# Shorter chunks of adj^T: 1280 words a partition in the body and 1024 and 512 in the tail, instead of 2048

## The chip, the cores and the metric

The kernel runs on the eight cores of one Trainium2 chip, each on its own 1250 rows of the output, with no exchange between them. The metric is the device time of the slowest core in microseconds (us). One profiled execution of the kernel before stands behind every row shown here; it was taken on its slowest core, core 3.

## The reference

x is 10000 x 128, adj is 10000 x 10000, everything float32.

```
h = item_feat @ W_item.T + b_item
b = x @ W_user.T + b_user
r = relu(adj @ h + b)
out = layernorm(x + r)          (over the 128 columns, eps 1e-5)
```

adj is what has to be read: 1250 rows x 10000 columns x 4 bytes, 50 MB for each core.

## The kernel before

**Layout.** The host hands each core adj^T of its rows, cut so that the 10000 item rows lie on the 128 partitions. A block is 128 items by the core's 1250 rows, so 1250 words (fp32) on each partition; there are 78 of them and a rest of 16 items. Four blocks make a group. `lay_out_units` makes 87 units, the pieces in which the engines work: in the body (17 groups) a unit is one block with all 1250 rows; in the tail (the last four groups) the rows are cut into three ranges of 498, 496 and 256 rows, and a unit is two blocks of one range, so 996, 992 or 512 words. Units 63 to 70 are the first range of the tail, 71 to 78 the second, 79 to 86 the third.

**The ring.** All of adj^T passes through one buffer in SBUF, `raw`, of 20000 words a partition (`LAP`). It is gone through five times (laps 0 to 4); lap 4 is the tail. Independently of the units, `lay_out_chunks` cuts each lap into chunks, the pieces in which SyncE's queue (SP) loads it: one DMA of 128 rows, a row being the chunk's words of one partition. A unit waits for every chunk that it shares words with (`CHUNKS_OF_UNIT`), and a chunk may be issued when the units of the lap before that lie in its place have been read (`RAW_BEFORE`), and when the chunk that used the same semaphore 16 chunks earlier has been read (`LOADS`, `FIRST_UNIT_OF_CHUNK`). SP issues chunks and pieces of item_feat (`items`) in program order in one queue; the items pieces stand ahead of the chunk at which the next groups begin.

**The work on a unit u.** ScalarE (ACT) copies the unit to fp32r as `adj_hi` (`split`, L485); VectorE (DVE) subtracts that from the raw words to give `adj_lo` (`rest`, L545) and by this frees the raw words for SP; TensorE (PE) adds h_lo*adj_hi, h_hi*adj_hi and h_hi*adj_lo into the three accumulators (`sum_unit`, L417), nine matmuls for a body unit and six for a tail unit. `adj_hi` and `adj_lo` are rings of 7500 words, so ACT is at most some six units ahead of PE. Beside it runs the h of a group four groups ahead: PE (`h_of`, L396), DVE (`h_add`, L529), ACT (`h_split`, L474), DVE (`h_rest`, L537).

**The end.** When a range is summed, DVE adds b and takes the maximum with x (`residual`, L553), PE subtracts the mean of each row by a matmul with a centring matrix (`centre_rows`, L438), ACT takes the squares and the root (`spread`, L491, L496), DVE scales (`normalise`, L561, L566) and SP stores. For the first two ranges this is put in between the units of the next range; for the last it stands at the end of the program.

All order on an engine is program order; nothing is rescheduled.

Of the kernel before, what the change touches and what calls it, by code (L numbers as in the profile page):

```python
# [53 lines left out]
LINE = 64  # L54
LAP_BLOCKS = 16
LAP = LAP_BLOCKS * ROWS
PIECE = 2048

BODY_UNIT = 1
TAIL_UNIT = 2  # L60
# [40 lines left out]
def cut(at, end, sizes):  # L101

    cuts = []
    while at < end:
        size = min(sizes[min(len(cuts), len(sizes) - 1)], end - at)
        if end - at - size < PIECE // 4:
            size = min(end - at, PIECE + PIECE // 4) if len(cuts) >= len(sizes) - 1 else size
        cuts.append((at, size))
        at += size
    return cuts  # L110


def lay_out_chunks():

    chunks, dram = [], 0

    def add(lap, at, words, parts):
        nonlocal dram
        pitch = -(-words // LINE) * LINE
        chunks.append(Chunk(lap, at, words, parts, pitch, dram))  # L120
        dram += parts * pitch

    add(0, UNITS[0].at, ROWS, REST)
    for lap in range(LAPS):
        end = max(u.at + u.words for u in UNITS[1:] if u.lap == lap)
        if lap == 0:
            cuts = cut(0, end, [1280, 1280, PIECE])
        elif lap < TAIL_LAP:
            cuts = cut(0, end, [PIECE])
        else:  # L130
            cuts, at = [], 0
            for s, (_, rows) in enumerate(RANGES):
                n = rows * TAIL_GROUPS * GROUP_BLOCKS
                last = s == len(RANGES) - 1
                cuts += cut(at, at + n, [1024, 1024, 1024, 512, 512] if last else [PIECE])
                at += n
        for at, words in cuts:
            add(lap, at, words, P)
    return chunks, dram


CHUNKS, ADJ_WORDS = lay_out_chunks()


# [502 lines left out]
```

## Time and profile before

| | |
|---|---|
| median of 3 runs | 185.9 us (185.21 to 186.14) |
| the profiled execution, its time | 186.13 us |
| its span on core 3, first to last instruction | 184.6 us |
| spans of the eight cores | 183.0 to 184.6 us |
| mean granted TensorE clock of the cores | 0.984 to 1.000 of full |
| DMA queue q1, share of 16 engines | 92.0% |
| PE, PE weight load, DVE, ACT busy | 172.8, 144.5, 141.3, 111.2 us |

Time and span differ by 1.5 us, which lies around the instructions. Busy time of an engine is the time in which it ran an instruction; a matmul's end is modelled, so PE busy is not PE at its peak rate. The share of the DMA engines is the time that packets were under way in them, whatever they waited for.

### The profile page before, as it was taken

How to read it: one execution, taken by the hardware profiler on the slowest of the kernel's cores; microseconds unless marked ns; L12 is line 12 of the kernel's file. 1: busy time of each engine (PE TensorE's matmuls, PEld its weight loads, DVE VectorE, ACT ScalarE, POOL GpSimd, SP SyncE). 2: the span in 40 equal slices, each digit the busy share in tenths (PEclk: the TensorE clock that was granted, in tenths of full speed). 3: DMA queues.
4: the chain of work that ended last, by engine and by line, in shares of the span. 5: the costliest groups of instructions: out<-in, count | busy, mean ns of one | idle time of the engine just before them, and what ended most of it. 6: DMA issues, size and time to landing. Idle time of an engine off the chain costs nothing.

```text
span 184.6 us, 2383 instructions; the slowest of 8 cores (183.0 to 184.6 us)
## 1 busy us (share of the span) xinstructions
PE 172.8 (94%) x900; PEld 144.5 (78%) x900; DVE 141.3 (77%) x145; ACT 111.2 (60%) x135; POOL 1.1 (1%) x8
## 2 busy tenths in 40 slices
PE   5899999986999999999999999997999999999981
PEld 1688878864878888888888788885888887688980
DVE  0478497946749779797789788885989986899861
ACT  3363474528566766567284846645775766698821
POOL 2000000000000000000000000000000000000000
PEclk9999999998799999999999999999999999999999
DMA  5999999999999999999999999999999999999210
GB/s 93 284 308 334 328 353 339 342 334 356 329 336 341 341 354 325 338 312 311 359 328 314 336 347 357 343 332 350 339 339 340 321 342 341 336 334 313 81 55 28
DMA packets 10866, 56.74 MB, mean 307 GB/s; under 512 B 1142, under 2 KB 2648, under 8 KB 5736
## 3 DMA queue, kind: packets, MB, share of 16 engines
q1 hardware_dynamic: 10856, 56.60, 92.0%
q8 instruction: 7, 0.11, 0.3%
q14 instruction: 3, 0.02, 0.1%
HBM read 55.96 MB, written 0.64 MB: 307 GB/s over the span
## 4 chain that ended last, share of the span: by engine, by line
PE 46%; DMA 45%; ACT 3%; DVE 3%; SPq 1%; issue 1%
DMA raw<-adj_t 43%; PE acc L417 39%; PE ps_h L396 5%; DMA items<-item_t 3%; ACT adj_hi L485 2%; DVE adj_lo L545 2%; PE ps_y L438 1%; PE acc L429 1%; SPq L326 0%; DVE h_sum L529 0%; ACT squares L491 0%; DVE y L553 0%; DVE o L566 0%; SPq L338 0%; SPq L341 0%
## 5 line engine op out<-in xcount | busy, mean ns | idle before, releaser
L545 DVE TENSOR_TENSOR adj_lo<-raw,adj_hi 128x1250 fp32r<-128x1250 f32 (+4 forms) x87 | 113.1, 1335 | 16.4 <-ACT adj_hi L485 16.1
L485 ACT CAST adj_hi<-raw 128x1250 fp32r<-128x1250 f32 (+4 forms) x87 | 96.0, 1139 | 48.5 <-DMA raw<-adj_t 48.3
L417 PE MATMUL acc<-adj_hi,h_lo 128*128 128x496 f32 (+3 forms) x237 | 63.2, 370 | 3.4 <-ACT adj_hi L485 3.2
L417 PE MATMUL acc<-adj_lo,h_hi 128*128 128x496 f32 (+3 forms) x237 | 62.1, 366 | 0.2
L417 PE MATMUL acc<-adj_hi,h_hi 128*128 128x496 f32 (+3 forms) x237 | 60.8, 360 | 0.0
L417 PEld LDWEIGHTS acc<-adj_hi,h_lo 128*128 128x128 f32 (+1 forms) x237 | 40.7, 195 | 10.8 <-issue 5.6
L417 PEld LDWEIGHTS acc<-adj_lo,h_hi 128*128 128x128 f32 (+1 forms) x237 | 40.6, 195 | 9.5 <-DVE adj_lo L545 3.8
L417 PEld LDWEIGHTS acc<-adj_hi,h_hi 128*128 128x128 f32 (+1 forms) x237 | 40.9, 194 | 6.2
L529 DVE TENSOR_TENSOR h_sum<-ps_h,item_side 128x512 f32<-128x512 f32 (+2 forms) x21 | 13.8, 656 | 16.7 <-PE ps_h L396 16.7
L396 PE MATMUL ps_h<-item_side,items 128*128 128x128 f32 (+1 forms) x158 | 23.7, 299 | 2.1 <-DMA items<-item_t 2.1
L396 PEld LDWEIGHTS ps_h<-item_side,items 128*128 128x128 f32 (+1 forms) x158 | 21.2, 207 | 5.2 <-issue 2.9
L474 ACT CAST h_hi<-h_sum 128x512 fp32r<-128x512 f32 (+2 forms) x21 | 12.4, 591 | 16.5 <-DVE h_sum L529 16.5
L537 DVE TENSOR_TENSOR h_lo<-h_sum,h_hi 128x512 fp32r<-128x512 f32 (+2 forms) x21 | 13.7, 654 | 2.9 <-ACT h_hi L474 2.9
L491 ACT ACTIVATE squares<-ps_y 128x128 f32<-128x128 f32 (+2 forms) x10 | 2.6, 276 | 4.5 <-PE ps_y L438 4.5
L438 PE MATMUL ps_y<-centre,y 128*128 128x128 f32 (+2 forms) x20 | 2.9, 281 | 0.7 <-DVE y L553 0.7
L445 PE MATMUL ps_y<-warm 128*128 128x512 bf16 x5 | 2.3, 629 | 1.2 <-DVE warm L569 1.2
L438 PEld LDWEIGHTS ps_y<-centre,y 128*128 128x128 f32 (+2 forms) x20 | 2.4, 188 | 1.3 <-issue 1.3
L553 DVE SCALAR_TENSOR_TENSOR y<-acc,user_side 128x498 f32<-128x498 f32 (+2 forms) x3 | 1.9, 649 | 1.9 <-PE acc L417 1.9
L429 PE MATMUL acc<-user_side,w_user_res 128*128 128x498 f32 (+2 forms) x6 | 2.3, 512 | 0.0
L445 PEld LDWEIGHTS ps_y<-warm 128*128 128x128 bf16 x5 | 0.6, 135 | 2.0 <-DVE warm L569 1.2
L561 DVE RECIPROCAL rstd<-std 128x3 f32<-128x3 f32 (+3 forms) x5 | 0.6, 154 | 2.0 <-ACT std L496 2.0
L491 ACT ACTIVATION_READ_ACCUMULATOR squares<-ps_y 128x1 f32 (+2 forms) x10 | 2.0, 205 | 0.0
(16 smaller groups left out, 7.8 us busy)
## 6 DMA issues: line engine op xcount, KB each, us to landing
raw<-adj_t SPq DMA_DIRECT2D x39, 1024.0 KB, 25.9
items<-item_t SPq DMA_DIRECT2D x8, 512.0 KB, 24.7
raw<-adj_t SPq DMA_DIRECT2D x2, 784.0 KB, 27.8
raw<-adj_t SPq DMA_DIRECT2D x3, 512.0 KB, 23.9
raw<-adj_t SPq DMA_DIRECT2D x2, 640.0 KB, 7.5
raw<-adj_t SPq DMA_DIRECT2D x1, 1183.0 KB, 28.5
raw<-adj_t SPq DMA_DIRECT2D x1, 927.0 KB, 29.0
raw<-adj_t SPq DMA_DIRECT2D x1, 912.0 KB, 23.9
```

The lines of the kernel that those rows point to most:

```text
L396: last = nc.tensor.matmul(ps_h[g % 2][0:parts, b, :], items[:, i % ITEM_SLOTS, at:at + parts], w_item_t, start=True, stop=True)
L417: last = nc.tensor.matmul(acc[s][:, 0:rows], weights[0:unit.parts, h_slot, unit.b0 + b, :], moving[0:unit.parts, at:at + rows], start=not ...
L429: nc.tensor.matmul(acc[s][:, 0:rows], w_user_res[:, :], x_t[:, first:first + rows], start=False, stop=False)
L438: last = nc.tensor.matmul(ps_y[s][0:n, q // P, :], y[:, at:at + n], centre[:, :], start=True, stop=True)
L445: nc.tensor.matmul(ps_y[0][:, :, :], warm[:, 0:P], warm[:, :], start=True, stop=True)
L474: nc.scalar.copy(h_hi[0:parts, g % H_SLOTS, 0:blocks, :], h_sum[0:parts, g % H_SUM_SLOTS, 0:blocks, :]).then_inc(h_hi_ready, 1)
L485: nc.scalar.copy(split_of(adj_hi, u), raw_of(UNITS[u])).then_inc(hi_ready, 1)
L491: last = nc.scalar.activation(squares[0:n, q // P, :], ps_y[s][0:n, q // P, :], ACT.Square, accum_out=sum_sq[0:n, s, q // P:q // P + 1])
L529: nc.vector.tensor_tensor(h_sum[0:parts, g % H_SUM_SLOTS, 0:blocks, :], ps_h[g % 2][0:parts, 0:blocks, :], bias, ALU.add).then_inc(h_sum_r ...
L537: nc.vector.tensor_tensor(h_lo[0:parts, g % H_SLOTS, 0:blocks, :], h_sum[0:parts, g % H_SUM_SLOTS, 0:blocks, :], h_hi[0:parts, g % H_SLOTS ...
L545: nc.vector.tensor_tensor(split_of(adj_lo, u), raw_of(UNITS[u]), split_of(adj_hi, u).bitcast(FP32), ALU.subtract).then_inc(lo_ready, 1)
L553: nc.vector.scalar_tensor_tensor(out=y[:, first:first + rows], in0=acc[s][:, 0:rows], scalar=b_user_col, in1=x_t[:, first:first + rows], o ...
```

## The change

Three constants and lists are changed. In the body each lap is cut into chunks of 1280 words a partition (the first two chunks of lap 0 had that size already). In the tail the first two ranges are cut into chunks of 1024 words and the last into chunks of 512. The rule on the rest at an end (`PIECE // 4`, now 320 words) then leaves a chunk of 800 or 830 words at the end of laps 0 to 3. There are 87 chunks instead of 53, for 87 units; the words in DRAM, pads included, are 12,513,280 in both. Units, rings, semaphores and every instruction of the compute engines stay.

```
-PIECE = 2048
+PIECE = 1280
+TAIL_PIECE = 1024
...
         if lap == 0:
-            cuts = cut(0, end, [1280, 1280, PIECE])
+            cuts = cut(0, end, [PIECE])
...
                 last = s == len(RANGES) - 1
-                cuts += cut(at, at + n, [1024, 1024, 1024, 512, 512] if last else [PIECE])
+                cuts += cut(at, at + n, [TAIL_PIECE // 2 if last else TAIL_PIECE])
```

First place, ACT at group 14 of the body: the h_hi copy that ends group 13, then the copies of units 51, 52, 53 and 54, then the next h_hi. A name raw_loaded with a number is the semaphore of the chunk with that number modulo 16. Before (raw_loaded1, 2 and 3 are chunks 33, 34 and 35):

```order
L474 CAST h_hi<-h_sum 128x512 [waits unit_used,h_sum_ready]
L485 CAST adj_hi<-raw 128x1250 [waits unit_used,raw_loaded1]
L485 CAST adj_hi<-raw 128x1250 [waits unit_used,raw_loaded2]
L485 CAST adj_hi<-raw 128x1250 [waits unit_used]
L485 CAST adj_hi<-raw 128x1250 [waits unit_used,raw_loaded3]
L474 CAST h_hi<-h_sum 128x512 [waits unit_used,h_sum_ready]
```

With the change (raw_loaded3 to 6 are chunks 51 to 54; a line number is one higher for the same line):

```order
L475 CAST h_hi<-h_sum 128x512 [waits unit_used,h_sum_ready]
L486 CAST adj_hi<-raw 128x1250 [waits unit_used,raw_loaded3]
L486 CAST adj_hi<-raw 128x1250 [waits unit_used,raw_loaded4]
L486 CAST adj_hi<-raw 128x1250 [waits unit_used,raw_loaded5]
L486 CAST adj_hi<-raw 128x1250 [waits unit_used,raw_loaded6]
L475 CAST h_hi<-h_sum 128x512 [waits unit_used,h_sum_ready]
```

No instruction moved; each copy now waits for a chunk of its own. Unit 52 is words 5000 to 6250 of lap 3: it waited for chunk 34, words 6144 to 8192, and waits now for chunk 52, words 5120 to 6400.

Second place, SP from the last items piece to the last chunk, the whole tail. Before:

```order
L326 DMA items<-item_t 128x512
L338 DMA raw<-adj_t 128x2366
L338 DMA raw<-adj_t 128x2048 x3
L338 DMA raw<-adj_t 128x1824
L338 DMA raw<-adj_t 128x2048 x3
L338 DMA raw<-adj_t 128x1792
L338 DMA raw<-adj_t 128x1024 x3
L338 DMA raw<-adj_t 128x512 x2
```

With the change:

```order
L327 DMA items<-item_t 128x512
L339 DMA raw<-adj_t 128x1280 x2
L339 DMA raw<-adj_t 128x830
L339 DMA raw<-adj_t 128x1024 x7
L339 DMA raw<-adj_t 128x800
L339 DMA raw<-adj_t 128x1024 x7
L339 DMA raw<-adj_t 128x768
L339 DMA raw<-adj_t 128x512 x8
```

The same words come in the same order, the tail in 24 DMAs instead of 13. Unit 71 (words 7968 to 8960 of lap 4) waited for the chunk to word 10016 and waits now for the one to word 8992.

## Rows read from the trace of the kernel before

**Rows 1.** The page, parts 1 and 3: engines; DMA queue, packets, MB, share.
```profile
PE 172.8 (94%) x900; PEld 144.5 (78%) x900; DVE 141.3 (77%) x145; ACT 111.2 (60%) x135; POOL 1.1 (1%) x8
...
q1 hardware_dynamic: 10856, 56.60, 92.0%
```

**Rows 2.** Core 3 by stretches: last three numbers are PE clock, DMA share, GB/s.
```profile
8.00:10.00 2.00, 2.00 (x8) 1.60 (x8) 1.53 (x2) 0.44 (x1) 0.00 (x0) 1.00 1.02 333
10.00:14.00 4.00, 4.00 (x15) 3.31 (x14) 2.67 (x3) 2.89 (x3) 0.00 (x0) 1.00 1.01 306
88.00:125.00 37.00, 36.94 (x206) 31.64 (x205) 31.15 (x28) 21.68 (x21) 0.00 (x0) 1.00 1.00 340
125.00:160.00 35.00, 33.73 (x169) 27.50 (x168) 28.22 (x26) 23.45 (x24) 0.00 (x0) 1.00 1.00 340
...
168.00:170.00 2.00, 2.00 (x11) 1.66 (x10) 2.00 (x3) 1.68 (x3) 0.00 (x0) 1.00 0.97 311
175.00:180.00 5.00, 4.33 (x37) 4.16 (x37) 3.31 (x9) 1.52 (x10) 0.00 (x0) 1.00 0.18 51
```

**Rows 3.** The chain that ended last, in order of time: start us, us, what.
```profile
97.76 28.24 DMA raw<-adj_t
126.00 0.02 issue
126.03 1.24 ACT adj_hi L485
...
127.40 1.39 PE acc L417 x6
...
163.11 10.87 PE acc L417 x54
173.97 0.89 PE ps_y L438 x8
174.86 4.28 PE acc L417 x36
179.14 0.02 issue
179.16 0.49 DVE y L553
```

**Rows 4.** Timeline of ACT: start us, us, instruction, [idle before, what ended it].
```profile
122.04 1.24 ACT L485 CAST adj_hi<-raw 128x1250 fp32r<-128x1250 f32 x1 [1.13 <-DMA raw<-adj_t]
126.03 2.37 ACT L485 CAST adj_hi<-raw 128x1250 fp32r<-128x1250 f32 x2 [2.75 <-DMA raw<-adj_t]
...
156.02 1.95 ACT L485 CAST adj_hi<-raw 128x996 fp32r<-128x996 f32 x2 [1.19 <-DMA raw<-adj_t]
158.94 1.95 ACT L485 CAST adj_hi<-raw 128x992 fp32r<-128x992 f32 x2 [0.97 <-DMA raw<-adj_t]
...
167.47 1.95 ACT L485 CAST adj_hi<-raw 128x992 fp32r<-128x992 f32 x2 [0.35 <-DMA raw<-adj_t]
169.74 4.66 ACT L485 CAST adj_hi<-raw 128x512 fp32r<-128x512 f32 x8 [0.32 <-DMA raw<-adj_t]
```

**Rows 5.** Timeline of PE, around unit 52 and at unit 71.
```profile
125.43 0.74 PE L417 MATMUL acc<-adj_lo,h_hi 128*128 128x498 f32 x3
127.40 0.82 PE L417 MATMUL acc<-adj_hi,h_lo 128*128 128x498 f32 x3 [1.24 <-ACT adj_hi L485]
...
160.27 0.61 PE L417 MATMUL acc<-adj_hi,h_lo 128*128 128x496 f32 x2
```

**Rows 6.** DMA issues by size: count, KB each, median us from issue to landing.
```profile
raw<-adj_t SPq DMA_DIRECT2D x39, 1024.0 KB, 25.9
...
raw<-adj_t SPq DMA_DIRECT2D x2, 640.0 KB, 7.5
```

**Rows 7.** Timeline of SP's queue, the last six chunks.
```profile
143.93 9.42 SPq L338 DMA_DIRECT2D raw<-adj_t  x6
```

**Rows 8.** Core 4 by stretches, same columns as core 3.
```profile
8.00:10.00 2.00, 2.00 (x8) 1.67 (x7) 1.87 (x2) 0.10 (x1) 0.00 (x0) 1.00 1.05 287
10.00:14.00 4.00, 4.00 (x15) 3.24 (x14) 2.15 (x2) 2.89 (x3) 0.00 (x0) 1.00 1.02 331
168.00:170.00 2.00, 2.00 (x10) 1.54 (x9) 1.26 (x2) 1.89 (x3) 0.00 (x0) 1.00 0.97 326
```

## The prediction

> **What bounds the kernel now.** I read the engines' busy times first. PE is busy for 94% of the span and the load queue for 92% of the 16 DMA engines' time [rows 1], so either may be the bound, and the averages don't tell. The stretches tell more: from 88 to 160 us the DMA engines are under way all the time, at 340 GB/s [rows 2]. At that rate the 56.6 MB of the queue [rows 1] take 166 us, so little time is left in which loading could be faster without a higher rate. The chain that ended last shows how it hands over [rows 3]: DMA up to 126.00, one copy on ACT, and from 127.40 on only PE until 179.14, then the last residual, centring, root and store.
>
> PE in that chain is no proof that PE sets the pace. The timeline of ACT shows that chunks still paced the work until late: nearly every pair of units in the tail began with a wait for its chunk, as at 156.02 and 158.94, and still at 167.47 and 169.74, and the chunks landed about 2.9 to 3.1 us apart [rows 4]. PE began unit 71 at 160.27 [rows 5], right behind ACT's copy at 158.94. Only from there on is PE the slower one: ACT ends its last copy at 169.74 + 4.66 = 174.40 [rows 4], and PE's last matmul ends 4.7 us later, at 179.14 [rows 3].
>
> So the bytes set the time, plus a lag: how long landed words lie about before PE gets them. A chunk of 2048 words holds 1.6 body units or two tail units, so the first of them waits for words that belong to the second. The change attacks that lag and nothing else.
>
> **The change part by part.** The sum is made against the profiled execution's 186.13 us (span 184.6), which is 0.23 us above the median of 185.9.
>
> *The lag in the body.* It counts only at the last DMA wait, for what is won earlier is lost at the next one. Unit 52 needed 106 words of chunk 34, which landed at 126.03; chunk 33 had landed at 122.04 [rows 4]. At 340 GB/s a word of 128 partitions takes 1.5 ns. The new chunk ends 1792 words sooner, so it lands 2.7 us sooner, at 123.3. PE was then still at unit 51; it stood idle for 1.24 us before 127.40 [rows 5]. That idle time goes: gain 1.24 us at this place, and PE would be late next, not the chunk.
>
> *The lag in the tail.* That gain reaches the end only if the chunks of the tail come sooner too. Unit 71 needs words to 8992, not 10016: 1024 words, 1.5 us sooner than 158.94. So ACT copies it at about 157.4, and PE, which followed ACT by 160.27 - 158.94 = 1.33 us, could begin at 158.8, 1.5 us sooner. The two places allow 1.24 and 1.5 us; the smaller holds. Behind unit 71 PE had no DMA wait, and each later unit's chunk comes sooner as well. The extra work between the units (the centring of a range, the squares on ACT) is moved earlier with its data, and stays where it was in the order. I take 1.2 us, with bounds of 0.6 (if half of it is eaten by ACT's squares and DVE's residual, which then sit nearer to the units' copies) and 1.5.
>
> *The end.* From 179.14 on nothing depends on chunks. Zero.
>
> *The issues on SP.* 34 more DMAs. Chunks of 1 MB land 25.9 us after their issue although one lands every 3 us [rows 6, 4], so eight or nine lie in the queue. The last six issues, chunks 47 to 52, took until 143.93 + 9.42 = 153.35 [rows 7]; chunk 43 landed only at 156.02 [rows 4], so ten were outstanding, and the issues took far longer than an instruction: the queue seems to hold SP back at about ten. If it still holds ten, that is 6.5 MB or 19 us of cover in the body, and ten chunks of 512 words are 2.6 MB or 7.7 us at the end, while a new issue is needed every 0.77 us. Cost zero; if the cover went, each issue would have to be made up by its own time.
>
> *More packets.* One row of a chunk is one packet. 34 chunks more make 4352 more rows and 34 x 16 more completion writes: 306 more on each engine. The rows give a cost for one from both sides. Nearest in size are the two early chunks of 1280 words, issued at the start and landed after 7.5 us [rows 6], so under way in 8 to 10: core 3 had 333 GB/s there and 306 in the stretch behind it, where 2048-word chunks began; core 4 had 287 and then 331 [rows 2, 8]. They differ in sign: no cost can be seen. Far smaller ones, the 512-byte rows of the stores, ran at 51 / 0.18 = 283 GB/s for a fully busy set of engines in 175 to 180 [rows 2], so a row took 28.9 ns instead of the 24.1 ns that 340 GB/s would give: 4.8 ns more each, 1.5 us for 306. In 168 to 170 the 1024-word chunks and the first stores ran at 311 on core 3 and 326 on core 4 [rows 2, 8]: against 340 that is 18 and 8 ns for a row of 4096 bytes, 5.5 and 2.5 us for 306. Below nothing, a gain of half a microsecond can't be excluded, as core 3's first pair shows. I take zero, by the rows nearest in size; the bounds are -0.5 and +5.5 us.
>
> The Trainium skill puts a price on a packet (DMA: Bandwidth & Descriptors, "Why small descriptors are slow"): about three cycles each inside the engine. With the same page's 850 MHz that is 3.5 ns, an estimate of 1.1 us for 306, and the sum would come to 185.8 instead of 184.7.
>
> Sum: 186.13 - 1.2 = 184.9 for the profiled execution, and 185.9 - 1.2 = **184.7** for the median.
>
> **The rivals.** A measurement of this kernel can tell about 0.5% from no change, 0.93 us.
>
> *Slower: each packet costs engine time.* The DMA engines have share 1.00 [rows 2]; if that means that they themselves are full, rather than waiting for memory, 306 packets more push every landing back. It turns the sign at 1.2 / 306 = 3.9 ns, and is a measurable loss from (1.2 + 0.93) / 306 = 7 ns. At 8 ns (core 4's row) the time is 185.9 - 1.2 + 2.5 = 187.2, at 18 ns (core 3's) 190.2. For it: the lower rates in 168 to 170. Against it: that stretch carries the first range's stores too, and the 1280-word stretches show nothing. Chance 0.22.
>
> *No difference: the gain is eaten.* Packets at 1 to 7 ns, or a tail lag that stays since ACT and DVE are the late ones. At 4.8 ns the time is 185.9 - 1.2 + 1.5 = 186.2; with a gain of 0.6 it is 185.3. Chance 0.28.
>
> *Much slower: a fixed time for each transfer, not overlapped.* Chunk 48, of 1024 words, came 169.74 - 167.47 = 2.27 us after the one ahead of it [rows 4], where half of a 2048-word chunk's 3.0 would be 1.5. If the 0.77 us over were a price for each transfer, 34 would cost 26 us: 211 us. Against it: 0.25 MB of stores began in that stretch and take 0.75 us at 340 GB/s, which is the whole of it; and between 122.04 and 126.03 a half-megabyte items piece and a chunk landed, 1.57 MB in 3.99 us, 394 GB/s, with no price for the second transfer. Chance 0.05. The Trainium skill has this rule (DMA: Bandwidth & Descriptors, "Measured (HBM→SBUF, 128 partitions, SWDGE, issued from GpSimd)"): batch to 1 MiB or more for 75% of the peak. It speaks against the change, which goes from 1 MB to 640 KB; by that rule loading would slow down at once, and the trace, with its queue of ten, doesn't bear it out.
>
> That the change does not do what it says is excluded by the order: each unit's copy waits for its own chunk, and the bytes are the same.
>
> **How the numbers follow.** The forecast has 0.45. The range goes from 183.9 (gain 1.5, packets at -0.5) to 188.0 (gain 1.2, packets at 11 ns); above it lie the rest of the packet rival and the fixed price, about 0.12 together, and below it 0.05. The forecast's own range is 183.9 to 185.0. Faster by over 0.5% has 0.45, within 0.5% 0.28, slower 0.22 + 0.05 = 0.27.
>
> **What the profile after would show.** If the lag is right: ACT's waits for raw come before nearly every unit, each shorter; PE's idle time of 1.24 us before a unit 52 is gone, and unit 71 starts on PE near 159; the last matmul ends near 177.9. If packets are free: 340 GB/s still from 88 to 160, and ACT's first copy of a 512-word unit not later than 168.6. If they cost: share still 1.00 but under 337 GB/s, and everything on ACT drifts later from lap to lap. A load share under 0.95 in the middle would mean that the queue ran dry; I don't expect it. I would be wrong if the rate moves either way by over 1%, for 1% of 166 us is more than the whole gain.

## The result and the profile after

The changed kernel is slower: ratio to the kernel before 1.0107, 95% interval 1.0079 to 1.0135, so 1.5 to 2.5 us on 186.06. The medians of seven runs each were 188.35 and 186.06 us. The profiled execution took 187.41 us (186.13 before), its slowest core, core 6, 185.6 us (184.6 before). Measured a second time beside other kernels, the ratio was 1.0085 (1.0038 to 1.0132). Some later executions ran in a slower state, with the cores of one die at a lower clock; no ratio here uses them.

The page of the changed kernel first: busy times, the DMA packets and the queue's share.

```profile
PE 175.0 (94%) x900; PEld 142.2 (77%) x900; DVE 143.0 (77%) x145; ACT 113.8 (61%) x135; POOL 1.1 (1%) x8
...
DMA packets 15763, 56.75 MB, mean 306 GB/s; under 512 B 1686, under 2 KB 3192, under 8 KB 15752
...
q1 hardware_dynamic: 15752, 56.60, 93.0%
```

The bytes are the same as in [rows 1], the packets of the queue 15752 instead of 10856: 306 more on each of the 16 engines, as counted ahead. What they do to the rate stands in the stretches of core 6 (last three numbers: PE clock, DMA share, GB/s):

```profile
88.00:125.00 37.00, 35.62 (x192) 29.30 (x191) 29.67 (x26) 21.96 (x21) 0.00 (x0) 1.00 1.00 333
125.00:160.00 35.00, 34.69 (x175) 28.24 (x173) 29.02 (x25) 23.47 (x23) 0.00 (x0) 1.00 1.00 337
```

333 and 337 GB/s where [rows 2] had 340 twice, with the engines under way all the time in both. Taken together that is 335, and it is the sign the prediction named for packets that cost: share 1.00, rate under 337. In the first stretch all eight cores show it, 331 to 335 GB/s against 338 to 341 before; in the second they hardly differ, 335 to 339 against 335 to 340, and no run here says why. Then ACT's timeline (start, us, idle before and its releaser), the copies of unit 52, unit 70, unit 71 and the last eight:

```profile
125.32 1.24 ACT L486 CAST adj_hi<-raw 128x1250 fp32r<-128x1250 f32 x1 [2.43 <-DMA raw<-adj_t]
...
157.87 1.03 ACT L486 CAST adj_hi<-raw 128x996 fp32r<-128x996 f32 x1 [0.59 <-DMA raw<-adj_t]
159.73 1.02 ACT L486 CAST adj_hi<-raw 128x992 fp32r<-128x992 f32 x1 [0.83 <-DMA raw<-adj_t]
...
172.01 5.09 ACT L486 CAST adj_hi<-raw 128x512 fp32r<-128x512 f32 x8 [0.25 <-DMA raw<-adj_t]
```

Nearly every unit now waits for its own chunk, as foreseen, but the chunks come late: unit 52 starts at 125.32 where 123.3 was forecast, unit 71 at 159.73 where it was 157.4 (and 158.94 before [rows 4]), and the 512-word units at 172.01 where 168.6 was the latest allowed. The chain that ended last, from the last DMA wait on:

```profile
123.13 21.05 DMA raw<-adj_t
144.17 0.02 issue
144.20 1.25 ACT adj_hi L486
...
145.58 1.39 PE acc L418 x6
...
175.22 0.90 PE ps_y L439 x8
176.12 4.28 PE acc L418 x36
180.39 0.03 issue
180.41 0.49 DVE y L554
```

PE's last matmul ends at 180.39 (179.14 before [rows 3]). ACT's last copy ends at 172.01 + 5.09 = 177.10 (174.40 before). So PE was 3.3 us behind the last copy instead of 4.7: the lag did shrink, by 1.4 us. But the last copy came 2.7 us later, which leaves the 1.3 us between the two profiled executions. Lag won, loading lost, and the loading was more.

The other cores show the same by the place of their last DMA wait. Before, it ended at 125 to 126 us, with unit 52, on six of the eight; with the change it ends at 163 to 164 us on six, with unit 74 in the second range. So on most cores loading was waited for nearly 40 us longer. This is core 0:

```profile
143.42 19.76 DMA raw<-adj_t
163.18 0.02 issue
163.21 1.02 ACT adj_hi L486
```

In the body, PE's idle time of 1.24 us before unit 52 [rows 5] is gone too: with the change the last matmuls of unit 51 and the first of unit 52 follow each other.

```profile
126.42 0.73 PE L418 MATMUL acc<-adj_lo,h_hi 128*128 128x498 f32 x3
126.99 0.74 PE L418 MATMUL acc<-adj_hi,h_lo 128*128 128x498 f32 x3
```

### The profile page after: what moved, and what is told of

It is laid out like the page before. It is cut to its first block, busy times and chain, and to the rows that moved or that the text cites. A ratio compares the mean times of both kernels' runs of the same rounds, so it can differ in the third digit from the quotient of the medians.

```text
span 185.6 us, 2450 instructions; the slowest of 8 cores (184.4 to 185.6 us)
## 1 busy us (share of the span) xinstructions
PE 175.0 (94%) x900; PEld 142.2 (77%) x900; DVE 143.0 (77%) x145; ACT 113.8 (61%) x135; POOL 1.1 (1%) x8
## 2 busy tenths in 40 slices
DMA packets 15763, 56.75 MB, mean 306 GB/s; under 512 B 1686, under 2 KB 3192, under 8 KB 15752
## 3 DMA queue, kind: packets, MB, share of 16 engines
q1 hardware_dynamic: 15752, 56.60, 93.0%
## 4 chain that ended last, share of the span: by engine, by line
DMA 50%; PE 29%; DVE 12%; ACT 4%; SPq 3%; issue 1%
DMA raw<-adj_t 47%; PE acc L418 24%; DVE adj_lo L546 9%; PE ps_h L397 3%; DMA items<-item_t 3%; ACT adj_hi L486 3%; SPq L339 3%; DVE h_sum L530 2%; PE ps_y L439 1%; ACT h_hi L475 1%; DVE h_lo L538 0%; ACT squares L492 0%; DVE y L554 0%; DVE o L567 0%; SPq L327 0%
## 5 line engine op out<-in xcount | busy, mean ns | idle before, releaser
L546 DVE TENSOR_TENSOR adj_lo<-raw,adj_hi 128x1250 fp32r<-128x1250 f32 (+4 forms) x87 | 114.6, 1337 | 21.4 <-ACT adj_hi L486 20.8
L486 ACT CAST adj_hi<-raw 128x1250 fp32r<-128x1250 f32 (+4 forms) x87 | 98.6, 1141 | 49.8 <-DMA raw<-adj_t 49.1
L418 PE MATMUL acc<-adj_hi,h_hi 128*128 128x496 f32 (+3 forms) x237 | 59.9, 356 | 0.0
L418 PEld LDWEIGHTS acc<-adj_lo,h_hi 128*128 128x128 f32 (+1 forms) x237 | 39.6, 190 | 12.3 <-DVE adj_lo L546 7.1
L418 PEld LDWEIGHTS acc<-adj_hi,h_lo 128*128 128x128 f32 (+1 forms) x237 | 40.0, 193 | 11.1 <-issue 6.2
L418 PEld LDWEIGHTS acc<-adj_hi,h_hi 128*128 128x128 f32 (+1 forms) x237 | 40.4, 192 | 6.1
L530 DVE TENSOR_TENSOR h_sum<-ps_h,item_side 128x512 f32<-128x512 f32 (+2 forms) x21 | 13.8, 655 | 12.0 <-PE ps_h L397 11.8
```

The lines of the kernel that those rows point to most:

```text
L418: last = nc.tensor.matmul(acc[s][:, 0:rows], weights[0:unit.parts, h_slot, unit.b0 + b, :], moving[0:unit.parts, at:at + rows], start=not ...
L486: nc.scalar.copy(split_of(adj_hi, u), raw_of(UNITS[u])).then_inc(hi_ready, 1)
L530: nc.vector.tensor_tensor(h_sum[0:parts, g % H_SUM_SLOTS, 0:blocks, :], ps_h[g % 2][0:parts, 0:blocks, :], bias, ALU.add).then_inc(h_sum_r ...
L546: nc.vector.tensor_tensor(split_of(adj_lo, u), raw_of(UNITS[u]), split_of(adj_hi, u).bitcast(FP32), ALU.subtract).then_inc(lo_ready, 1)
```

## The experiments

Two theories of the loss stood at the start. A: each packet costs a fixed time of its DMA engine. B: each transfer does. Beside them: C, the short chunks of the tail do harm; D, with about ten transfers outstanding, shorter ones mean fewer bytes in the queue; E, the places of the rows in DRAM. The kernel before took some 189.7 us in most of the measurements from here on and 187.5 us in the last, so all is given as ratios to it as it ran beside them, and kernels from different measurements are compared by these ratios; packets are counted from the pages. Edits are shown against the kernel before, unless said otherwise, and shortened at `...`.

**e1_body_only.**

```
-PIECE = 2048
+PIECE = 1280
+TAIL_PIECE = 2048
...
-                cuts += cut(at, at + n, [1024, 1024, 1024, 512, 512] if last else [PIECE])
+                cuts += cut(at, at + n, [1024, 1024, 1024, 512, 512] if last else [TAIL_PIECE], TAIL_PIECE)
```

The last argument keeps the tail's old rule on the rest at an end; in the next edit it is the smallest rest that stays a chunk of its own.

> Chunks of 1280 words in the body alone, tail as before: 76 chunks. Theory A (each packet costs DMA engine time; the loss of 2.3 us plus the lag gain of 1.2 us, over 306 packets more on each engine, is 11 ns each): 207 packets more, +2.3 us, and no tail gain to pay for it: 188.0 to 188.5. Theory B (each transfer costs, 3.5 us / 34 = 0.1 us): 23 more, +2.4 us, the same. Theory C (the tail's short chunks are what hurts): no change, 186.1 or up to 1 us less.

Ratio 1.0100 (1.0065 to 1.0136), +1.9 us. With 14179 packets against 10866, 207 more on each engine, that is 9 ns each. Theory C falls: the body alone loses as much as the whole change. Its tail is that of the kernel before, and there all eight cores have their last DMA wait in the tail, ending between 150 and 167 us.

**e2_tail_only.**

```
-                cuts += cut(at, at + n, [1024, 1024, 1024, 512, 512] if last else [PIECE])
+                cuts += cut(at, at + n, [512] if last else [1024], 320)
```

> Body as before, tail in chunks of 1024 and 512 words: 64 chunks. Theory A: 99 packets more on each engine, +1.1 us, lag gain in the tail at most -1.2 us: 185.5 to 186.5. Theory B: 11 transfers more, +1.1 us, the same. Theory C (the tail hurts): 187 or more.

Ratio 0.9967 (0.9936 to 0.9998), -0.6 us: the 99 packets more, at 9 to 10 ns 0.9 to 1.0 us, are more than paid, which by subtraction puts the lag's gain at some 1.5 us. The waits agree: on seven of its eight cores the last one for DMA ends at 128 to 130 us, with unit 52, and none is left in the tail.

**e3_two_packets.** Transfers as before, but the DRAM layout and the source pattern cut each row into two.

```
-                src = adj_t[chunk.dram:chunk.dram + chunk.parts * chunk.pitch].rearrange("(p w) -> p w", p=chunk.parts)
+                src = adj_t[chunk.dram:chunk.dram + n * chunk.parts * chunk.pitch].rearrange(
+                    "(h p w) -> p h w", h=n, p=chunk.parts)
```

> The 53 chunks of the kernel before, but each row of a chunk is moved as two packets of half its words (the halves lie apart in DRAM): 4096-byte packets, 416 data packets more on each engine, no transfer more, lag and queue in transfers as before. Theory A (11 ns a packet): +4.6 us, 190.7, and the rate from 88 to 160 us falls from 340 to about 330 GB/s. Theory B (a price for each transfer) and theory D (fewer bytes outstanding, since SP is held at about ten transfers): no change, 186.1, at 340 GB/s.

Ratio 1.0212 (1.0170 to 1.0255), +4.0 us for 17522 - 10866 = 6656 packets, 416 on each engine: 9.7 ns each. The stretches of its core 5:

```profile
88.00:125.00 37.00, 34.78 (x184) 29.67 (x183) 28.54 (x26) 21.52 (x21) 0.00 (x0) 0.95 1.00 325
125.00:160.00 35.00, 33.68 (x176) 27.72 (x175) 28.19 (x26) 22.42 (x22) 0.00 (x0) 1.00 1.00 323
```

where e2_tail_only, with the body of the kernel before, had on its core 6 in the same measurement

```profile
88.00:150.00 62.00, 57.87 (x313) 48.38 (x311) 49.01 (x44) 37.92 (x37) 0.00 (x0) 1.00 1.00 334
```

334 down to 324, at share 1.00 in both. No transfer was added, so B and D can't be the cause of this loss; E could, since the halves of a row now lie apart. l_near and l_far below part the two.

**e4_seven_deep.**

```
-LOADS = 16
+LOADS = 7
```

> The kernel before with 7 semaphores for the chunks instead of 16, so that at most 7 chunks of 1 MB are outstanding, as many bytes as ten or eleven chunks of 640 KB. Theory D (fewer bytes in the queue make the loading slower): 1 to 2 us slower, 187 to 188. Theories A and B: no change, 186.1, with 17 to 20 us from issue to landing in place of 25.9.

Ratio 1.0022 (0.9990 to 1.0054), within the uncertainty. The median time from issue to landing was 21.0 us for its chunks of 1 MB, where it was 22.0 us for the changed kernel's of 640 KB; so about as many bytes lay in the queue, and D gives at most half a per cent, not the 1%.

**e5_pitch.** Against the changed kernel:

```
-        pitch = -(-words // LINE) * LINE
+        pitch = 2048 if parts == P else -(-words // LINE) * LINE
```

> The changed kernel, with the rows of all its 128-row chunks laid 8192 bytes apart in DRAM (as the 2048-word rows were) instead of close behind each other: the packets stay as short and as many, only the places in DRAM change. Theory A (number of packets): as the changed kernel, 1.0% slower than before. Theory E (it is the places of the rows in DRAM, how the 16 engines' reads fall on the memory): the rate comes back and the time is that of before less the lag gain, 0.3 to 0.6% faster.

Ratio 1.0547 (1.0501 to 1.0594). Neither expectation: places in DRAM do matter, in the other direction. Giving the short rows their old distance did not bring the rate back but cost another 4%. l_gap below takes this up.

**e6_big_body.**

```
-PIECE = 2048
+PIECE = 4096
+TAIL_PIECE = 2048
...
-            cuts = cut(0, end, [1280, 1280, PIECE])
+            cuts = cut(0, end, [1280, 1280, 2048, 2048, PIECE])
```

> The body in chunks of 4096 words (behind two of 1280 and two of 2048), the tail as before: 35 chunks of 128 rows instead of 52. Theory A, 10 ns a packet: 153 packets fewer on each engine, -1.5 us, so 0.8% faster if the lag in the body does not reach the end, and a higher rate from 88 to 160 us than the kernel before. If the packets cost nothing below some length, or the lag of 4096 words reaches the end: no change or up to 1% slower.

Ratio 1.0088 (1.0059 to 1.0117), slower, against the forecast of Theory A. The rate was no higher than e2_tail_only's 334 with 2048-word rows:

```profile
88.00:125.00 37.00, 34.19 (x194) 29.66 (x194) 28.66 (x26) 23.50 (x23) 0.00 (x0) 1.00 1.00 333
```

and what grew among its waits is that for another transfer, the items piece behind a 2 MB chunk (waiting engine, what for: us in total, times, longest):

```profile
PEld ps_h L397 <- DMA items<-item_t: 9.0, 4, 5.0
PE ps_h L397 <- DMA items<-item_t: 8.7, 5, 4.6
```

In the kernel before PE waited 2.1 us in all for items. That this wait made the kernel slower was not tested by itself.

**Loading alone.** The next kernels leave out the load of item_feat and user data and all compute, and store zeros: they load adj^T, wait for the chunk some places back before each issue, and end. The core of the edit, against the changed kernel, with DEEP = 8 for all but l512 (14) and l4096 (4):

```
+            for c, chunk in enumerate(CHUNKS):
+                if c >= DEEP:
+                    b = c - DEEP
+                    sp.wait_ge(raw_loaded[b % LOADS], 16 * (b // LOADS + 1))
```

*l2048* (PIECE = 2048 throughout):

> Only the loading: every chunk of adj^T is loaded in pieces of 2048 words, at most 8 outstanding, no item_feat, no compute, and zeros are stored as output. All theories: 50 MB at about 340 GB/s, some 150 to 155 us. It is the base for the next one.

*l1280* (PIECE = 1280):

> The same loading alone, in pieces of 1280 words, at most 8 outstanding (5 MB): 29 chunks and 261 packets more on each engine than with 2048. Theory A at 10 ns: 2.6 us longer than l2048 and a rate 1.7% lower. Theory B (each transfer 0.1 us): 2.9 us longer, so this run does not part A from B; theory of interference between loading and the engines' own use of SBUF: no difference here.

163.95 and 166.88 us in one measurement, +2.9 us for (12441 - 8264) / 16 = 261 packets: 11 ns each (2.6 us and 10 ns by the ratios, 0.8651 and 0.8788, and uncertain by almost half). The 150 to 155 us expected for l2048 counted the bytes at the full rate alone: 50.6 MB at the 336 GB/s shown below take 151 us, and the rest lies at the start and behind the last chunk. No other engine computes here, so the price does not need their use of SBUF.

*l_near* and *l_far* (rows as two packets, side by side or in two blocks; `-` and `+` show how one differs from the other):

```
-NEAR = True
-ORDER = "(p h w) -> p h w"
+NEAR = False
+ORDER = "(h p w) -> p h w"
```

> Loading alone, in 53-chunk manner as l2048 (2048 words, at most 8 outstanding, zeros stored, no compute), but each row goes as two packets of 1024 words that lie 256 bytes apart in DRAM, so the places are nearly those of l2048 and transfers are as many; some 368 packets more on each engine. Theory A (number of packets, 10 ns each): 3.7 to 4 us longer than l2048, about 167.8. Theory E (places in DRAM): no longer than l2048, 164.

> The same with the two halves of a row in two separate blocks of 128 rows, half a megabyte apart, as in e3_two_packets. Theory A: the same as l_near, 167.8. Theory E: longer than l_near by most of 4 us.

Ratios to the kernel before 0.8789 and 0.8809, l2048 had 0.8651: +2.6 and +3.0 us for 384 packets, 7 and 8 ns each. That is less than the 3.7 to 4 us that Theory A forecast, and clear of the nothing of E. The two intervals overlap (0.8745 to 0.8834 and 0.8768 to 0.8850). So cutting rows nearly in place costs about as much as moving the halves: it is mainly their number. The difference of 0.4 us that E could claim is uncertain by some 1.1 us.

*one2048* and *one1280* (the kernels l2048 and l1280 on core 0 alone):

```
-    for core in range(CORES):
+    for core in range(1):
```

> l2048 on core 0 alone, the other seven cores idle (the rows of core 0 are returned for all): if memory shared with the neighbours holds the rate at 334 to 340 GB/s, this is clearly faster, 400 GB/s or more, 125 us; if the 16 DMA engines themselves are full, it stays at 340.

> l1280 on core 0 alone. If a packet costs engine time (theory A in its literal form), 261 more cost 10 ns each here too, 2 to 3 us over one2048. If the price is a matter of shared memory, there is none here: equal to one2048 within 0.5 us.

127.99 and 130.62 us, +2.63 us for the same 261 packets: 10 ns each. From 20 to 120 us the first moved

```profile
20.00:120.00 100.00, 0.00 (x0) 0.00 (x0) 1.00 1.01 423
```

and the second

```profile
20.00:120.00 100.00, 0.00 (x0) 0.00 (x0) 1.00 1.02 416
```

with l2048 on eight cores at

```profile
20.00:120.00 100.00, 0.00 (x0) 0.00 (x0) 1.00 1.00 336
```

and l1280 at

```profile
20.00:120.00 100.00, 0.00 (x0) 0.00 (x0) 1.00 1.00 328
```

Read down, 423 to 336: with its neighbours at work a core has a fifth less, so something shared holds the rate. The Trainium skill has that rule (HBM Reference, "Specifications (TRN2)": about 425 GB/s alone, about 358 for each when both cores of a pair stream), and these rows agree for the first figure; the second came out lower here. Read across, both pairs lose about 2%: the packets' price does not hide under the shared limit.

The traces also hold every packet by itself, and there the price stands directly. On one core alone a row of 8192 bytes took 313 ns of its engine and one of 5120 bytes 201 ns, in the mean. A price in proportion to the bytes would make that 196 ns; a line through both leaves 13 ns for a row of no length, an estimate. On eight cores it is 394 and 251 ns, which leaves 12 ns. And the 4-byte write that ends each transfer on each engine took 9 ns in every one of these kernels, one core or eight. So a transfer too has a price, of one such write, and the counts above contain it.

*l512* and *l4096* (PIECE = 512 and 4096):

> Loading alone in pieces of 512 words, at most 14 outstanding: 192 full-width transfers instead of 48, 1152 data packets and 144 completions more on each engine than l2048. If the price is one per packet, 7 ns (l_near) to 11 ns (l1280), this takes 163.95 + 9 to 14 us, 173 to 178. If short packets cost more than in proportion, over 180.

> Loading alone in pieces of 4096 words, at most 4 outstanding: 23 transfers fewer, 207 packets fewer on each engine. One price per packet: 1.5 to 2.3 us shorter than l2048, 161.7 to 162.5. If 8192-byte packets are already where the shared memory alone sets the pace: 164 as before.

175.93 us and ratio 0.9275, +11.8 us against l2048 by the ratios, for (29002 - 8264) / 16 = 1296 packets: 9 ns each, at 310 GB/s. So the price is about the same for 2048-byte packets as for 5120-byte ones. l4096 took 163.43 us, ratio 0.8610 (0.8582 to 0.8637) against l2048's 0.8651 (0.8598 to 0.8704): -0.8 us for 207 packets fewer, where 9 ns would have given -1.9; the intervals overlap, so between 8192 and 16384 bytes the times hardly tell 9 ns from nothing. The rate speaks for nothing gained: l4096 moved

```profile
20.00:120.00 100.00, 0.00 (x0) 0.00 (x0) 1.00 1.00 332
```

where l2048 had 336, and e6_big_body was no faster either.

*l_gap* (against l1280, with another pitch):

```
-        pitch = -(-words // LINE) * LINE
+        pitch = 1984 if parts == P else -(-words // LINE) * LINE
```

> l1280 with its rows 7936 bytes apart in DRAM (gaps, but not a power of two; e5_pitch had 8192). If reading with gaps is what slowed e5_pitch by another 4.5%: over 170 us. If it was the distance of 8192 with only 5120 read of each: 166.9, as l1280.

170.63 us, ratio 0.8990 (0.8964 to 0.9016) against l1280's 0.8788: gaps alone cost 2.3%, 3.8 us, without the power of two. Of e5_pitch's further 4.5% about half is thus the gaps; that the rest is the distance of 8192 bytes is not shown, since e5_pitch was the whole kernel and not the loading alone.

**e8_aligned.** A version with a short lag and no more packets; `exact` cuts at the sizes given.

```
-            cuts = cut(0, end, [PIECE])
+            cuts = exact(0, end, [2500] * 8)
...
-                cuts += cut(at, at + n, [1024, 1024, 1024, 512, 512] if last else [PIECE])
+                cuts += exact(at, at + n, ([2 * TAIL_UNIT * rows] * 4, [TAIL_UNIT * rows] * 8, [1024, 1024, 1024, 512, 512])[s])
```

> A version that keeps packets few and cuts the lag: chunks are exact multiples of units, 2500 words (two units) in the body, 1992 (two units) in the first range of the tail, 992 (one unit) in the second, the third as in the kernel before. Two transfers fewer than before, so theory A puts no price on it; each chunk ends with a unit, which takes away the wait for the words of the next one. Lag gain 0.5 to 1 us against the kernel before: ratio 0.995 to 0.997. If its ends don't matter: 1.000.

Ratio 0.9983 (0.9959 to 1.0007), no difference that the measurement can tell. Its chain shows that another wait took the place of the one removed, on its slowest core and on five others: the last DMA wait is for items now, then PE without a gap. PE waited 9.1 us in all for items, against 2.1 us in the kernel before.

```profile
117.27 28.25 DMA items<-item_t
145.53 0.04 issue
145.57 1.16 PE ps_h L409 x8
146.73 19.16 PE acc L430 x90
```

**e9_second_range.** Short chunks only in the second range of the tail.

```
-                cuts += cut(at, at + n, [1024, 1024, 1024, 512, 512] if last else [PIECE])
+                cuts += cut(at, at + n, ([PIECE], [1024, 1024, 1024, 1024, 1024, 1024, 1024, 768], [1024, 1024, 1024, 512, 512])[s])
```

> The kernel before with only the second range of the tail in chunks of 1024 words (eight instead of four): 36 packets more on each engine, 0.3 us at 9 ns, placed where the lag reaches the end: gain up to 1.2 us. Ratio 0.995 to 0.998. If the lag gain in e2_tail_only came from the third range or from chance: 1.000 to 1.002.

Ratio 0.9951 (0.9914 to 0.9988): faster than the kernel before, by 0.2 to 1.6 us, for 36 packets. The gain that the forecast put in the second range is borne out; whether chunks as short in the first and third range add anything is not, as e2_tail_only's interval overlaps this one.

**after_again.** The changed kernel as it stands.

> The changed kernel once more, beside the others on this chip. Theory A with the lag gain: 306 packets at 9 to 10 ns, +2.8 to 3.0 us, less 1.2 to 1.4: ratio 1.007 to 1.010; the first measurement had 1.0107. e1_body_only, without the tail, had 1.010.

Ratio 1.0085, inside the expected 1.007 to 1.010.

## Why the prediction was wrong

It forecast 184.7 us, faster; the kernel became 1% slower, at 188.35 us just above the range's 188.0. The step that failed is the price of the packets, taken as zero. Going by its own steps:

*What bounds the kernel.* Right: loading sets the time, PE follows. The share was 0.98 to 1.01 from 88 to 160 us on every core of every kernel that computes, and a rate 1.5% lower there came out as 2.7 us at ACT's last copy.

*The lag in body and tail, 1.2 us with bounds 0.6 and 1.5.* Right in kind, and in size as far as can be told: the distance from ACT's last copy to PE's last matmul fell by 1.4 us, PE's 1.24 us of idle time before unit 52 went, and e2_tail_only and e9_second_range are faster. That behind unit 71 no DMA wait would be left held before on core 3, but not with the change, where six cores waited for unit 74.

*The issues on SP, zero.* Not contradicted: seven outstanding chunks instead of ten changed nothing that can be told (1.0022). But [rows 7] was read wrongly. Of the six issues in its 9.42 us only the last two took long, 3.0 and 2.1 us, and through the body of the kernel before SP waited for DVE to free the ring (us in total, times, longest):

```profile
SPq L338 <- DVE adj_lo L545: 111.7, 39, 7.9
```

With the change an issue took 1.35 us in the median, where it was 0.33 before, and the share stayed at 1.00 all the same.

*More packets, zero.* This is the step that failed. The count of 306 was right, the price was not: it is 9 to 10 ns in the full kernels with a 1280-word body or two packets a row, and with loading alone 9 to 11 ns for shorter chunks, on eight cores and on one, and 7 to 8 for rows in two packets. 306 at 9.5 ns are 2.9 us; less 1.4 of lag gives +1.5, and the measured interval starts there (1.5 to 2.5); the second measurement, 1.0085, is +1.6. What the first has above that is not accounted for, unless the price was 11 ns. The zero came from "the rows nearest in size", stretches of 2 and 4 us on two cores whose rates scattered from 287 to 333 GB/s. A price of 10 ns makes rows of 5120 bytes some 6 GB/s slower than rows of 8192, an eighth of that scatter, so those rows could not have shown it. "They differ in sign" was read as "no cost", and it meant "nothing can be read". The estimate from the 512-byte stores, 4.8 ns, was half. Core 4's row of 168 to 170 us with its 8 ns was near by luck: the share there was 0.97, which the stores' estimate took into account and this one did not; at full share the two cores' rows give 2 and 12 ns. The price did stand in the trace of the kernel before, packet by packet: 9 ns for each 4-byte write at a transfer's end, and 196 ns for a row of 4096 bytes against 385 ns for one of 8192, so 7 ns more when a row is cut in two. The Trainium skill's cycles (DMA: Bandwidth & Descriptors, "Why small descriptors are slow"), worked out to 3.5 ns, an estimate, have a fixed price for each packet, as the runs do, but at a third of its size; the measured 9 to 11 ns decides.

*The rivals.* The slower one, packets at 8 ns with 187.2 us, came out, with the point at which it decides (7 ns) rightly placed; it had 0.22. Its condition did not: it was said to hold if the engines themselves are full rather than waiting for memory, and the price is paid with the neighbours at work, where something shared holds the rate, as well as without them. The fixed price for each transfer is out: e3_two_packets lost 4.0 us without one transfer more, and l512 moved 256 KB at a time at 310 GB/s, where the rival's 0.77 us for each of its 144 transfers more would be 111 us and it lost 11.8.

*What stays open.* Why the price does not hide although something shared holds the rate at 336 of 423 GB/s is not shown, only that it doesn't. Whether a transfer has a small price beyond the 9 ns of its last write isn't settled: l1280 (11 ns a packet with 29 transfers more) and l_near (7 ns with none) would leave room for some 40 ns each, within their uncertainty. l1280 and l512 also had fewer bytes outstanding than l2048 (5 and 3.7 MB against 8); e4_seven_deep settles that only down to 7 MB, so a part of their loss may be theory D's.

## What to carry to other kernels

Where a stage is bound by loading, count the packets an edit adds to each DMA engine and price them: here some 7 to 11 ns for each packet added when rows of 8 KB are cut into rows of 2 to 5 KB, on top of the time for the bytes, and the write at a transfer's end counts as one. Shorter chunks paid here at the place where a consumer waits near the end; there a few of them gain more than they cost (0.9951), while short chunks everywhere lost 1%. And a price may be taken as zero from a row only if the row's scatter is smaller than the effect that would decide the sign.

## What the runs showed of the hardware

The price of a packet is nearly the same for rows of 2048 and 5120 bytes (9 and 11 ns) and for one core alone and eight (10 and 11 ns); from 8192 to 16384 bytes no gain in rate was seen (336 and 332 GB/s). The 4-byte write at the end of a transfer takes 9 ns of each engine. Rows with gaps between them in DRAM load more slowly: 7936 bytes apart with 5120 read cost 2.3% of the loading against rows close together, and in e5_pitch rows 8192 bytes apart cost 4.5% of the kernel. DMA share stayed at 1.00 or 1.01 at 310, 328, 336 and 423 GB/s: it says that the engines have something under way, not how near they are to a limit.
